# An expert layer with its weights standing and its tokens moving, the token halves made half a job ahead

### What does this kernel compute?

```python
def _moe_forward(x, gate_w, gate_b, w1, b1, w2, b2, ln_g, ln_b):
    logits = (x @ gate_w + gate_b) / TEMP
    topk_vals, topk_idx = jax.lax.top_k(logits, TOP_K)
    keep = jax.nn.one_hot(topk_idx, E, dtype=jnp.bool_).any(-2)
    masked = jnp.where(keep, logits, -jnp.inf)
    gate_probs = jax.nn.softmax(masked, axis=-1)
    h = jnp.einsum('bsd,edf->bsef', x, w1) + b1
    h = jax.nn.gelu(h, approximate=False)
    expert_out = jnp.einsum('bsef,efd->bsed', h, w2) + b2
    out = jnp.einsum('bse,bsed->bsd', gate_probs, expert_out)
    mu = out.mean(-1, keepdims=True)
    var = out.var(-1, keepdims=True)
    out = (out - mu) / jnp.sqrt(var + EPS) * ln_g + ln_b
    return out
...
    x = x + _L0_xattn_ref(_layernorm(x, axis=-1), ctx_768, L0_xattn_g_x, L0_xattn_b_x, L0_xattn_g_c, L0_xattn_b_c, L0_xattn_Wq, L0_xattn_Wk, L0_xattn_Wv, L0_xattn_Wo)
    x = x + _L0_attn_ref(_layernorm(x, axis=-1), L0_attn_W_qkv, L0_attn_W_o)
    x = x + _L0_ffn_ref(_layernorm(x, axis=-1), L0_ffn_gate_w, L0_ffn_gate_b, L0_ffn_w1, L0_ffn_b1, L0_ffn_w2, L0_ffn_b2, L0_ffn_ln_g, L0_ffn_ln_b)
    return x
```

### What was edited?

`mm1` makes the hidden values already transposed. For each 128 of them, the 128 x 128 piece of w1 is the standing operand and the 128 tokens move; a block fills a whole bank, four pieces side by side, and there are four banks for the four blocks. The transposes `hT_fill` are gone. The hidden values now lie on partitions, so bias and scale are a column each: `gelu` reads the bank, scales, adds the bias and takes the function in one operation for each piece of 128, and VectorE's `bias` is gone. `h_hi` and `h_lo` read the result from SBUF, where they read a bank. The columns of b1 are made once, by 16 transposes ahead of the jobs, and the 1 MB broadcast of b1 for each expert is gone. The token halves have two buffers (`turn`), and the next job's are made after this job's second block; the loops on TensorE, VectorE and ScalarE therefore run over pairs of jobs. The order of the work on the engines is rewritten around this.

```diff
-        b1_rows = arena[:, 0:4096]
+        b1_back = arena[0:EXPERTS, 2048:4096]
...
-        xT_high, xT_low = [arena[:, 6656 + 256 * i:6912 + 256 * i].bitcast(F16).rearrange("p (c t) -> p c t", c=KD) for i in range(2)]
+        xT_high, xT_low = [[arena[:, at + 256 * i:at + 256 * (i + 1)].bitcast(F16).rearrange("p (c t) -> p c t", c=KD) for at in (6656, 512)]
+                           for i in range(2)]
...
-            sp.dma_start(b1_rows[:, slot * FF:(slot + 1) * FF], b1[e:e + 1, :].to_broadcast([P, FF])).then_inc(experts_in, 16)
...
+            sp.dma_start(b1_back, b1[:, :]).then_inc(b1_back_in, 16)
...
             def gelu(j, fb):
-                act.wait_ge(h_biased, FB * j + fb + 1)
-                nc.scalar.activation(h_sb[:, fb % 2, :], h_sb[:, fb % 2, :], ACT.Gelu).then_inc(h_act, 1)
+                act.wait_ge(h_full, FB * j + fb + 1)
+                if fb >= 2 or not isinstance(j, int) or j > 0:
+                    act.wait_ge(hT_out, FB * j + fb - 1)
+                for c in range(4):
+                    last = nc.scalar.activation(h_sb[:, fb % 2, c * P:(c + 1) * P], bank[fb][:, c * P:(c + 1) * P], ACT.Gelu,
+                                                bias=now_act[:, 4 + 4 * fb + c:5 + 4 * fb + c], scale=now_act[:, 0:1])
+                last.then_inc(h_act, 1)
 
             def h_hi(j, fb):
-                act.wait_ge(hT_full, FB * j + fb + 1)
+                act.wait_ge(h_act, FB * j + fb + 1)
                 if fb >= 2 or not isinstance(j, int) or j > 0:
                     act.wait_ge(mm2_done, 1 + FB * j + fb - 1)
-                nc.scalar.activation(hT_high[:, fb % 2, :, :].rearrange("p c t -> p (c t)"), bank[2 + fb % 2][:, :], ACT.Identity,
-                                     scale=now_h[:, 0:1]).then_inc(hT_high_done, 1)
+                nc.scalar.activation(hT_high[:, fb % 2, :, :].rearrange("p c t -> p (c t)"), h_sb[:, fb % 2, :], ACT.Identity,
+                                     scale=now_act[:, 2:3]).then_inc(hT_high_done, 1)
...
+            def job(j, turn, first=False, last=False):
                 e = 0 if first else act.value_load(job_e[0:1, bass.ds(j, 1)], min_val=0, max_val=EXPERTS - 1)
                 slot = e % 2
+                act_now(j, e)
+                if first:
+                    act.wait_ge(experts_in, 48)
+                    v_hi(j, 0, slot)
+                gelu(j, 0)
                 if not first:
-                    h_hi(j - 1, 3)
-                v_scale_act(j, e)
-                gelu(j, 0)
-                v_hi(j, 0, slot)
-                act.wait_ge(now_h_ok, j + 1)
+                    v_hi(j, 0, slot)
                 h_hi(j, 0)
                 gelu(j, 1)
+                if not first and not last:
+                    x_hi(j + 1, 1 - turn)
                 v_hi(j, 1, slot)
                 h_hi(j, 1)
                 gelu(j, 2)
                 v_hi(j, 2, slot)
-                if not last:
-                    x_hi(j + 1)
-                else:
+                h_hi(j, 2)
+                if last:
                     v_hi(j, 3, slot)
-                h_hi(j, 2)
                 gelu(j, 3)
+                if first:
+                    x_hi(j + 1, 1 - turn)
                 if not last:
                     v_hi(j, 3, slot)
-
-            x_hi(0)
-            job(0, True, False)
+                h_hi(j, 3)
...
+            with act.Fori(1, JOBS - 2, 2) as j:
+                job(j, 1)
+                job(j + 1, 0)
+            job(JOBS - 2, 1)
+            job(JOBS - 1, 0, last=True)
...
-            def bias(j, fb, slot):
-                dve.wait_ge(h_full, FB * j + fb + 1)
-                if fb >= 2 or not isinstance(j, int) or j > 0:
-                    dve.wait_ge(hT_full, FB * j + fb - 1)
-                nc.vector.scalar_tensor_tensor(out=h_sb[:, fb % 2, :], in0=bank[fb % 2][:, :], scalar=now_b[:, 0:1],
-                                               in1=b1_rows[:, bass.ds(slot * FF + fb * 512, 512)],
-                                               op0=ALU.mult, op1=ALU.add).then_inc(h_biased, 1)
...
+            def job(j, turn, first=False, last=False):
                 e = 0 if first else dve.value_load(job_e[0:1, bass.ds(j, 1)], min_val=0, max_val=EXPERTS - 1)
                 slot = e % 2
-                b_scale_now(j, e)
-                bias(j, 0, slot)
-                if not first:
-                    h_lo(j - 1, 3)
                 h_scale_now(j, e)
-                if not first:
-                    slot_before = slot_of(j - 1)
-                    v_lo(j - 1, 3, slot_before)
                 v_scale_now(j, e)
                 if not last:
                     dve.wait_ge(xt_out, j + 1)
                     scales_now(j + 1)
-                bias(j, 1, slot)
+                v_lo(j, 0, slot)
                 h_lo(j, 0)
-                v_lo(j, 0, slot)
+                if not first and not last:
+                    dve.wait_ge(now_ok, j + 2)
+                    x_lo(j + 1, 1 - turn)
                 if not first:
+                    slot_before = slot_of(j - 1)
                     y_copy(j - 1, slot_before)
                 y_scale_now(j, e)
                 if not first:
                     y_gate(j - 1)
-                bias(j, 2, slot)
-                gate_now(j)
+                    gate_now(j)
+                v_lo(j, 1, slot)
                 h_lo(j, 1)
-                v_lo(j, 1, slot)
-                if last:
-                    v_lo(j, 2, slot)
-                bias(j, 3, slot)
-                if not last:
+                v_lo(j, 2, slot)
+                h_lo(j, 2)
+                if first:
                     dve.wait_ge(now_ok, j + 2)
-                    x_lo(j + 1)
-                h_lo(j, 2)
-                v_lo(j, 3 if last else 2, slot)
+                    x_lo(j + 1, 1 - turn)
+                v_lo(j, 3, slot)
+                h_lo(j, 3)
+                if first:
+                    gate_now(j)
...
-            with dve.Fori(2, JOBS - 1) as j:
-                job(j, False)
-            job(JOBS - 1, False, True)
-            h_lo(JOBS - 1, 3)
+            with dve.Fori(2, JOBS - 1, 2) as j:
+                job(j, 0)
+                job(j + 1, 1)
+            job(JOBS - 1, 0, last=True)
...
+            def mm1(j, turn, fb, e):
                 if fb == 0:
                     pe.wait_ge(xt_out, j + 1)
-                    pe.wait_ge(experts_in, e * 64 + 64)
-                if fb >= 2 or not isinstance(j, int) or j > 0:
-                    pe.wait_ge(h_biased, FB * j + fb - 1)
-                for k in range(KD):
-                    high, low = [moe_flat16[:, bass.ds((e % 2) * 32768 + (2 * k + i) * FF + fb * 512, 512)] for i in range(2)]
-                    nc.tensor.matmul(bank[fb % 2][:, :], xT_low[:, k, :], high, start=(k == 0), stop=False)
-                    nc.tensor.matmul(bank[fb % 2][:, :], xT_high[:, k, :], high, start=False, stop=False)
-                    last = nc.tensor.matmul(bank[fb % 2][:, :], xT_high[:, k, :], low, start=False, stop=(k == KD - 1))
+                    pe.wait_ge(experts_in, e * 48 + 48)
+                if not isinstance(j, int) or j > 0:
+                    pe.wait_ge(h_act, FB * (j - 1) + fb + 1)
+                elif fb == 2:
+                    pe.wait_ge(b1_cols_ok, 1)
+                for c in range(4):
+                    into = bank[fb][:, c * P:(c + 1) * P]
+                    for k in range(KD):
+                        high, low = [moe_flat16[:, bass.ds((e % 2) * 32768 + (2 * k + i) * FF + fb * 512 + c * P, P)] for i in range(2)]
+                        nc.tensor.matmul(into, high, xT_low[turn][:, k, :], start=(k == 0), stop=False)
+                        nc.tensor.matmul(into, high, xT_high[turn][:, k, :], start=False, stop=False)
+                        last = nc.tensor.matmul(into, low, xT_high[turn][:, k, :], start=False, stop=(k == KD - 1))
                 last.then_inc(h_full, 1)
-
-            def hT_fill(j, fb):
-                pe.wait_ge(h_act, FB * j + fb + 1)
-                if fb >= 2 or not isinstance(j, int) or j > 0:
-                    pe.wait_ge(hT_out, FB * j + fb - 1)
-                for c in range(4):
-                    last = nc.tensor.transpose(bank[2 + fb % 2][:, c * P:(c + 1) * P], h_sb[:, fb % 2, c * P:(c + 1) * P], ident[:, :])
-                last.then_inc(hT_full, 1)
 
             def mm2(j, fb):
...
                     last = nc.tensor.matmul(Y[:, :], hT_high[:, fb % 2, c, :], low, start=False, stop=(fb == 3 and c == 3))
                 last.then_inc(mm2_done, 1)
 
-            def job(j, first, last):
+            def job(j, turn, first=False, last=False, behind=True):
                 e = 0 if first else pe.value_load(job_e[0:1, bass.ds(j, 1)], min_val=0, max_val=EXPERTS - 1)
-                mm1(j, 0, e)
+                mm1(j, turn, 0, e)
                 if not first:
-                    hT_fill(j - 1, 3)
-                    mm2(j - 1, 2)
-                mm1(j, 1, e)
```

(198 more changed lines are left out.)

### Where does the old version spend its time?

One profiled execution on the slowest core, in us unless ns is written; L12 is line 12 of the kernel. 1 busy time (PEld: TensorE's weight loads), 2 busy tenths in 40 slices (PEclk: granted clock), 3 DMA queues, 4 the chain that ended last, 5 costly groups with the idle time before them and its releaser, 6 DMA issues. The chain is left out here.

```text
span 1356.6 us, 27037 instructions
## 1 busy us (share of the span) xinstructions
PE 1283.9 (95%) x8496; PEld 847.3 (62%) x8497; DVE 1030.7 (76%) x2244; ACT 893.4 (66%) x1464; POOL 220.2 (16%) x271
## 2 busy tenths in 40 slices
PE   7999999999999999999998789999999999999990
PEld 7768768687686786876966544555545455555550
DVE  5775878877878788878776668878787878777784
ACT  3577777686777776867778145666666666666662
POOL 1001002021120020211200221212121111212103
PEclk9999999999999999999999899999999999999995
DMA  9537255173272452732716990863635355701014
GB/s 366 177 103 246 87 180 194 66 266 136 97 255 85 178 193 66 267 135 98 255 63 223 368 348 17 309 239 94 225 108 209 117 198 185 265 15 31 15 16 131
DMA packets 71109, 224.79 MB, mean 166 GB/s; under 512 B 5719, under 2 KB 5957, under 8 KB 64917
## 3 DMA queue, kind: packets, MB, share of 16 engines
q1 hardware_dynamic: 64704, 210.03, 42.2%
q0 software_dynamic: 6336, 14.24, 5.1%
q10 hardware_dynamic: 28, 0.01, 0.0%
HBM read 177.78 MB, written 46.48 MB: 165 GB/s over the span
## 5 line engine op out<-in xcount | busy, mean ns | idle before, releaser
L1710 PE MATMUL bank<-moe_w 128*128 128x257 f32 x768 | 188.7, 383 | 0.0
L1710 PEld LDWEIGHTS bank<-moe_w 128*128 128x128 f32 x768 | 137.9, 190 | 17.7
L764 PE MATMUL bank<-moe_w,arena 128*128 (+1 forms) x368 | 139.5, 379 | 0.7 <-DVE arena L621 0.7
L765 PE MATMUL bank<-moe_w,arena 128*128 (+1 forms) x368 | 139.5, 379 | 0.0
L766 PE MATMUL bank<-moe_w,arena 128*128 (+1 forms) x368 | 139.5, 379 | 0.0
L494 ACT ACTIVATE wosT<-moe_w,now_v_act 128x1024 f16 (+1 forms) x90 | 98.5, 1141 | 25.7 <-PE bank L786 25.7
L1102 ACT ACTIVATE moe_w<-bank,cols,ugain 128x512 f32<-128x512 f32 x96 | 74.5, 777 | 59.6 <-PE bank L1760 58.7
L576 DVE SCALAR_TENSOR_TENSOR arena<-bank,now_b,arena 128x512 f32<-128x512 f32 x92 | 69.0, 750 | 49.0 <-PE bank L766 45.1
L1332 DVE TENSOR_TENSOR moe_w<-bank,moe_w 128x512 f16<-128x512 f32 (+1 forms) x96 | 65.4, 689 | 48.2 <-ACT moe_w L1116 45.8
L432 POOL DMA_INDIRECT acc_rows<-arena,job_idx x23 | 36.8, 1599 | 388.8 <-DVE arena L653 388.8
L486 ACT ACTIVATE arena<-bank,now_h 128x512 f16<-128x512 f32 x92 | 63.6, 691 | 51.3 <-PE bank L774 35.8
(11 more groups left out here) (290 smaller groups left out, 3152.3 us busy)
## 6 DMA issues: line engine op xcount, KB each, us to landing
moe_w<-in_L_ffn_w_dram SPq DMA_DIRECT2D x46, 1024.0 KB, 6.3
moe_w<-w_halves SPq DMA_DIRECT2D x8, 4096.0 KB, 13.1
moe_w<-in_L_ffn_w_dram SPq DMA_DIRECT2D x8, 4096.0 KB, 25.2
w_halves<-moe_w SPq DMA_DIRECT2D x48, 512.0 KB, 4.6
arena<-in_ctx_dram SPq DMA_DIRECT2D x32, 384.0 KB
arena<-in_L_ffn_w_dram SPq DMA_DIRECT2D x10, 1024.0 KB, 4.8
blocks<-in_L_ffn_w_dram SPq DMA_DIRECT2D x8, 1024.0 KB, 4.8
arena<-in_L_ffn_b_dram SPq DMA_DIRECT2D x8, 1024.0 KB, 27.1
```

What stands on the lines that cost most here:

```text
L764: nc.tensor.matmul(bank[fb % 2][:, :], xT_low[:, k, :], high, start=(k == 0), stop=False)
L765: nc.tensor.matmul(bank[fb % 2][:, :], xT_high[:, k, :], high, start=False, stop=False)
L1710: last = nc.tensor.matmul(bank[h][:, 0:KEYS], qkT[:, c, b, h * P:(h + 1) * P], cnT[:, b % 2, c, :], start=(c == 0), stop=(c == KC - 1))
```

### How fast was the old version?

| | |
|---|---|
| time, median of 3 | 1356.52 us (1356.29 to 1357.77) |
| the profiled execution | 1358.24 us, span 1356.6 us |
| TensorE busy, whole span | 1283.9 us (95%) |
| VectorE busy, whole span | 1030.7 us (76%) |
| ScalarE busy, whole span | 893.4 us (66%) |
| stretch 740 to 840 us (end of attention, routing, first job) | TensorE busy 14.45, 14.18, 15.72, 17.67, 19.93 us of each 20 |
| stretch 1100 to 1200 us (jobs) | TensorE 99.99 us, VectorE 80.88, ScalarE 64.68, granted clock 1.00 |
| stretch 1320 to 1357 us (the end) | TensorE 5.99 us of 37 |

### What was expected?

TensorE was taken to bound the expert stage: 1.76 us of transposes removed, less the first layer's rise from 10.35 to about 10.7 us, saves about 1.4 us a job, 33 us over 23 jobs; forecast 1,326 us, range 1,314 to 1,390.

### What happened to the run time?

New time over old: 0.984, so faster.

The changed kernel takes 1335.43 us (median of 4, 1333.69 to 1336.43) against 1356.69 us: a ratio of 0.984 (95% interval 0.983 to 0.986), 21.3 us less. The prediction had 1,326 us, 30.5 us less.

A forecast was written before the change was run, and what follows sets the result against it.

The forecast's parts named there:

- TensorE sets the time of a job: Expert stage: a job is TensorE pieces end to end, 22.9 us each, 527 us for 23 jobs.
- the transposes lie on its path: TensorE's chain in the expert stage: removing 16 transposes a job takes away 4 x 0.44 = 1.76 us.
- the term in the sum: TensorE's chain: the removed hidden-value transposes, counted as 4 x 0.44 = 1.76 us a job.
- weight loads hide behind 128 columns: First layer on TensorE: each load-and-matmul pair in f16 takes about 0.055 us, though a load alone shows 98 ns.
- the first layer goes from 10.35 to about 10.7 us a job: First layer on TensorE: 192 matmuls of 128 columns replace 48 of 512, at about 0.055 us a pair.
- a less likely other outcome: First layer: late register-made addresses leave loads unhidden, kernel 1,510 us, or about 1,415 half hidden; slower overall given 0.28.
- its own sum: Expert jobs: 1.76 us removed, first layer 10.35 to about 10.7; about 1.4 us less a job, 33 us in 23.
- ScalarE and VectorE stay off the path: Expert jobs: VectorE loses the bias pass; ScalarE's quarter gelu passes, about 0.29 us each, bring it to about 17 of 21.5 us.
- products made half a job ahead leave slack and bring no new wait: Expert jobs: each product is ready half a job before use, several us of slack, so no new wait.
- the first job and the turn of b1 might cost a us or two: Start of the expert stage: the first job and the b1 turn ahead of it may add a us or two.

### Why was the prediction right in its direction and too large in its size?

**The cause of the measured time.** The change gains 21 us because it takes 16 transposes a job off TensorE, an engine that has no gap. With bare transposes put back in their place the kernel took 1359.8 us, 24 us more, and was slower than the kernel before. Of what the removal could give, 18 us are eaten by the register operations that make the weight addresses of the first layer (`mm1`) on TensorE's queue, its row of instructions: with constant addresses there the changed kernel took 1317.2 us, while the same edit left the kernel before at 1356.2 us.

**That TensorE sets the time of a job, and that the transposes lie on its path: right.** They took 48.0 us from first to last, 40.5 us of it plain work (92 x 0.44 us, the term in the sum), 4.5 us waits in the first jobs, and the rest a step of 0.16 us too much at each turn of the loop.

**That weight loads hide behind 128 columns: right.** A pair takes 0.056 us in the chain with the array fed, as worked out from the pace of f32 pairs and of a short f16 run in the trace of before, while a load shows 98 ns by itself. The Trainium skill ("TensorE: Matmul & The Clock Gate", "Wait — 56ns, not 53.3ns?") has 55.6 ns for 128 columns at the 2.4 GHz level; this trace, at a granted clock of 1.00, agrees with its 0.056 us. The Trainium skill, in the same page's "Back-to-back issue gap", gives about 81 ns for pairs with a load, and there the measurement decides: with constant addresses 48 pairs took 2.68 us, 56 ns each, every one with its own load. A pace of 84 to 86 ns is seen only where the register operations set it (47 steps in 3.93 to 4.03 us, in blocks behind a wait with the tokens made late).

**That the first layer goes from 10.35 to about 10.7 us a job: the step that failed.** It came out at 11.6 us (266.3 us over 23 jobs); with constant addresses it was 10.8. The prediction named the reason, weight addresses made in registers in the time of short matmuls, but put it wholly into a less likely other outcome, at 1,415 to 1,510 us, with the price of unhidden loads (98 ns), and left it out of its own sum. The runs show a part of it in the kernel as it stands: 32 register operations a block at 0.124 us are 3.97 us, more than the 2.68 us of the block, and only what the queue did ahead during the second layer (`mm2`; 8 to 12 of the 32) saves the rest. The price could not be had from the matmul rows; it stood in the trace of before as the step between register operations, 0.123 to 0.124 us there too, hidden behind matmuls of 0.216 us.

**That the forecast of 1,326 us missed by only 9: in part luck.** The first layer cost 25.3 us more where the sum had 8 (0.35 us a job), a miss of 17 us. Against it stood gains that the sum did not have: 7.5 us because the removed transposes had cost 48.0 us and not 40.5, and 3.5 us because the first layer started 1.5 us earlier where up to 2 us of delay were allowed for.

**That ScalarE and VectorE stay off the path: right.** The quarter passes of gelu took 0.37 us each (137.1 us for 368), not 0.29, and ScalarE rose to 81%, but TensorE waited neither for it nor for VectorE in the steady jobs.

**That products made half a job ahead leave slack and bring no new wait: right, and worth more than was said.** With the next job's tokens made late, behind this job's fourth block, the kernel took 1375.9 us: 12.8 us of waits, and 24.5 us more in the first layer, because a wait that holds also ends the queue's lead: 1 of 32 register operations was done when the block began.

**That the first job and the turn of b1 might cost a us or two: not seen.** The first expert matmul started 1.5 us earlier.

### What carries over to other kernels?

Before long matmuls are exchanged for several short ones with loads of their own, count the addresses that come from a register: on TensorE's queue each new one cost 0.124 us here, and that must fit into the array's time for the matmuls it serves, or into the time of matmuls with fixed addresses nearby. Work of fixed addresses between such blocks, and inputs ready long before their wait, let the queue run ahead; a wait that holds costs its own length and then the lead.

### What was not expected of the hardware?

- One register operation each 0.124 us on TensorE's queue, whether one or two matmuls use the address; recorded as lasting 0.046 us. Whether the other 0.08 us belong to the operation or to the first instruction that takes its address from the register was not tried.
- The lead of the queue at a block's start was 12 register operations, with the 18 matmuls that go with them, in nearly every block, and no greater with transposes between the blocks. Where a turn of the loop begins it was 8, and the block took 0.5 us longer than the first block of the turn's other job.
- None of this shows as a wait: the chain gives the time to the matmuls themselves, as pieces of 0.12 and 0.37 us among pieces of 0.06 and 0.22.
